# Two elementwise products move from VectorE to GpSimd, and a factor moves behind a transpose

### What is the reference?

```python
def bi_wkv(r, k, v, w, u, time_emb):          # r = x, k = v = fside
    ...                                       # forward and backward decayed sums of exp(k), exp(k) * v
    base = sigmoid(r) * (num / maximum(den, 1e-8))
    return base * (0.8 + 0.2 * tf)

def attn(x):                                  # W_in, W_decay, W_gate, W_out: 512 x 512
    inp, decay, gate = silu(x @ W_in + b), sigmoid(x @ W_decay + b), sigmoid(x @ W_gate + b)
    state = decay * state + (1 - decay) * inp # along time
    return (gate * state) @ W_out + b_out

x = x + attn(bi_wkv(x, fside, fside, w1, u1, cond))      # x: 4 x 512 x 512
x = x + moe(bi_wkv(x, fside, fside, w2, u2, cond))       # router x @ Wg, top 2 of 8 experts
```

### What does the change do?

GpSimd gets two functions. `second_out(b - 2)` multiplies the second ratio by the sigmoid; it is called inside `conditioning(b)` after the products of tile 2. `gated(b - 1)` makes the recurrence's last product, gate times state, and is called at the end of `conditioning(b)`. VectorE keeps both for the steps without conditioning. GpSimd's product has no third operand for the factor `neg_scale`, so the factor moves: ScalarE applies it while it evicts the transposed rows, and VectorE while it copies the logits out of PSUM.

```diff
+        def second_out(b):
+            pool.wait_ge(s_sig2, b + 1)
+            pool.wait_ge(s_ratio, 2 * CT * (b + 1))
+            g.tensor_tensor(sig[:], ratio2[:, bass.ds(b % 2, 1)].rearrange("p o c t -> p (o c) t"), sig[:],
+                            ALU.mult).then_inc(s_r2, 1)
+
+        def gated(b):
+            for e in range(CT):
+                pool.wait_ge(s_rec_steps, 2 * CT * b + 2 * (e + 1))
+                g.tensor_tensor(z_gate[:, e], z_gate[:, e], z_in[:, e], ALU.mult).then_inc(s_y, 1)
+
         def conditioning(b):
 
             for s in range(CT + 1):
@@ -353,6 +364,10 @@
                     newton(b * CT + (s - 1), s - 1)
                 if s < CT:
                     products(b * CT + (s + 1), (s + 1) % CT)
+                if s == 1 and at_least(b, 2):
+                    second_out(b - 2)
+            if at_least(b, 1):
+                gated(b - 1)
@@ -630,7 +645,9 @@
             act.wait_ge(s_to, 2 * TT * b + TT + i + 1)
-            a.activation(r2_rows[:, i, 0:C], row_bank(i, banks)[:], ACT.Copy).then_inc(s_ev_r2, 1)
+            act.nop(nofuse=True)
+            a.activation(r2_rows[:, i, 0:C], row_bank(i, banks)[:], ACT.Copy,
+                         scale=neg_scale[:, bass.ds(b, 1)]).then_inc(s_ev_r2, 1)
@@ -821,7 +838,7 @@
-        def recurrence(b):
+        def recurrence(b, gated_here):
@@ -829,7 +846,8 @@
                 steps.do(v.tensor_tensor_scan(z_in[:, e], z_dec[:, e], z_in[:, e], 0.0, ALU.mult, ALU.subtract))
-                v.tensor_tensor(z_gate[:, e], z_gate[:, e], z_in[:, e], ALU.mult).then_inc(s_y, 1)
+                if gated_here:
+                    v.tensor_tensor(z_gate[:, e], z_gate[:, e], z_in[:, e], ALU.mult).then_inc(s_y, 1)
@@ -841,16 +859,15 @@
         def second_out(b):
             dve.wait_ge(s_sig2, b + 1)
-            v.scalar_tensor_tensor(out=sig[:], in0=ratio2[:, bass.ds(b % 2, 1)].rearrange("p o c t -> p (o c) t"),
-                                   scalar=neg_scale[:, bass.ds(b, 1)], in1=sig[:],
-                                   op0=ALU.mult, op1=ALU.mult).then_inc(s_r2, 1)
+            v.tensor_tensor(sig[:], ratio2[:, bass.ds(b % 2, 1)].rearrange("p o c t -> p (o c) t"), sig[:],
+                            ALU.mult).then_inc(s_r2, 1)
@@ -in select
-            st.do(v.tensor_copy(logit[:], ps_logit))
+            st.do(v.tensor_scalar(logit[:], ps_logit, neg_scale[:, bass.ds(b, 1)], None, ALU.mult))
@@ -911,7 +928,7 @@
-                if tail and s == 1:
+                if tail and s == 1 and not cond:
                     second_out(b - 2)
@@ -921,7 +938,7 @@
             if gates:
-                recurrence(b - 1)
+                recurrence(b - 1, not cond)
```

### Where does the old version spend its time?

The page is one execution under the profiler, slowest core; times in us unless marked ns, Lnnn a source line. Parts: engine busy times, 40 slices in busy tenths (PEclk is TensorE's granted clock), DMA queues, the critical chain, the costliest instruction groups (busy, mean ns, idle before and its releaser), DMA issues.

```text
span 1263.7 us, 16714 instructions
## 1 busy us (share of the span) xinstructions
PE 1051.8 (83%) x5058; PEld 830.8 (66%) x5059; DVE 693.6 (55%) x1026; ACT 527.8 (42%) x845; POOL 306.5 (24%) x251
## 2 busy tenths in 40 slices
PE   1045886886899719999999999999897997999994
PEld 0022343433457519998999899889786886988883
DVE  6989899899872523334333433445454343333553
ACT  5354645835844202334233333334454333333453
POOL 4767727547530230001000200020202002000202
PEclk9998897987998759999999999999998998999997
DMA  7151150111021351114311622253535135211721
GB/s 245 39 160 34 65 182 32 67 68 66 0 82 43 145 202 68 66 67 127 89 66 66 151 101 97 103 115 133 157 130 171 66 133 140 69 66 66 189 87 20
DMA packets 63420, 125.53 MB, mean 99 GB/s; under 512 B 4726, under 2 KB 4762, under 8 KB 63384
## 3 DMA queue, kind: packets, MB, share of 16 engines
q1 hardware_dynamic: 54728, 107.91, 24.5%
q0 software_dynamic: 8656, 17.13, 6.7%
HBM read 93.04 MB, written 35.22 MB: 101 GB/s over the span
## 4 chain that ended last, share of the span: by engine, by line
PE 57%; issue 4%; ACT 1%; POOL 0%; DVE 0%; DVEq 0%; ACTq 0%; POOLq 0%
PE ps_h L1099 9%; PE ps_h L1101 9%; PE ps_y L1110 9%; PE ps_h L1100 9%; PE ps_y L1111 9%; PE ps_y L1112 9%; PE ps_t L1073 1%; POOL out_dram L1052 0%; ACT xh L1209 0%; ACT y L1216 0%; ACT w1h L1181 0%; DVE w1l L1232 0%; DVEq L1154 0%; DVE hl L1271 0%; DVEq L105 0%
## 5 line engine op out<-in xcount | busy, mean ns | idle before, releaser
L1099 PE MATMUL ps_h<-xh,w1h 128*128 128x320 f32 (+3 forms) x768 | 250.7, 326 | 38.2 <-issue 36.3
L1101 PE MATMUL ps_h<-xh,w1l 128*128 128x320 f32 (+3 forms) x768 | 246.3, 321 | 0.0
L1100 PE MATMUL ps_h<-xl,w1h 128*128 128x320 f32 (+3 forms) x768 | 246.2, 321 | 0.0
L1271 DVE SCALAR_TENSOR_TENSOR hl<-ps_h,hh 128x320 fp32r<-128x320 f32 (+1 forms) x192 | 107.0, 558 | 229.0 <-ACT hh L1205 224.3
L1052 POOL DMA_INDIRECT out_dram<-y,token x40 | 63.2, 1579 | 692.2 <-ACT y L1216 514.9
L1110 PE MATMUL ps_y<-w2h,hh 128*128 128x512 f32 (+1 forms) x528 | 206.8, 392 | 1.0 <-DVE hl L1271 1.0
L1111 PE MATMUL ps_y<-w2h,hl 128*128 128x512 f32 (+1 forms) x528 | 206.8, 392 | 0.0
L1112 PE MATMUL ps_y<-w2l,hh 128*128 128x512 f32 (+1 forms) x528 | 206.0, 390 | 0.0
L1205 ACT ACTIVATE hh<-ps_h 128x320 fp32r<-128x320 f32 (+1 forms) x192 | 94.3, 491 | 266.8 <-PE ps_h L1101 266.6
L1235 DVE TENSOR_TENSOR w2l<-raw,w2h 128x512 fp32r<-128x512 f32 x128 | 88.5, 692 | 198.0 <-ACT w2h L1184 197.1
L428 PE MATMUL ps_mm<-r1T,wm 128*128 (+1 forms) x320 | 162.3, 659 | 21.3 <-ACT z_in L590 14.4
(11 more groups left out here) (190 smaller groups left out, 1291.4 us busy)
## 6 DMA issues: line engine op xcount, KB each, us to landing
raw<-in_L_ffn_w_dram SPq DMA_DIRECT2D x64, 1024.0 KB
slots<-r_rows SPq DMA_DIRECT2D x8, 1302.5 KB, 15.2
rows<-slots SPq DMA_DIRECT2D x8, 1302.5 KB, 9.1
f_rows<-in_fside_BxSxS_dram SPq DMA_DIRECT2D x5, 1024.0 KB, 5.4
rows<-in_x_dram SPq DMA_DIRECT2D x4, 1024.0 KB, 6.2
out_dram<-x_rows SPq DMA_DIRECT2D x4, 1024.0 KB, 5.3
slots<-r_rows POOLq DMA_DIRECT2D x1, 1302.5 KB
rows<-slots SPq DMA_DIRECT2D x5, 260.5 KB, 3.9
```

The source lines that it names most:

```text
L1099: nc.tensor.matmul(o, w1h[:, j, dt, :], xh[:, dt, lo:hi], start=(dt == 0), stop=False)
L1100: nc.tensor.matmul(o, w1h[:, j, dt, :], xl[:, dt, lo:hi], start=False, stop=False)
L1101: last = nc.tensor.matmul(o, w1l[:, j, dt, :], xh[:, dt, lo:hi], start=False, stop=(dt == CT - 1))
L1271: v.scalar_tensor_tensor(out=hl[:, j % 2, lo:hi], in0=ps_h[:, bank, 0:hi - lo], scalar=0.0, in1=hh[:, j % 2, lo:hi].bitcast(F32), op0=ALU.max,
```

### What were the times without the change?

| what | value |
|---|---|
| time, median of 3 | 1264.4 us (1262.67 to 1265.08) |
| the profiled execution: time, span | 1265.84 us, 1263.7 us |
| PE busy | 1051.8 us (83%) |
| DVE busy | 693.6 us (55%) |
| ACT busy | 527.8 us (42%) |
| POOL busy | 306.5 us (24%) |

### Faster or slower?

New time over old: 1.0068, so slower.

The change made the kernel slower: 1273.34 us (median of 20 executions, 1262.36 to 1277.16) against 1263.32 us before (20 executions beside them), ratio 1.0068 with a 95% interval of 1.005 to 1.0086. The executions of the changed kernel fall into two groups, 15 at 1271 to 1277 us and 5 at 1262 to 1266, and the one that was profiled is of the second group (1264.39 us, span 1262.6). So a second trace was taken of the same code (1274.76 us, span 1273.0).

The account below looks back on a forecast made before the run. VectorE was taken to bound the kernel where the change acts, TensorE the rest. From 1264.4 us, +7 for the second output and +1 for the recurrence, less some slack, gave 1269 us, range 1260 to 1278.

Parts of the forecast that it names:

- VectorE bounds the kernel there: Conditioning stretches up to 350 us: VectorE busy 43.9 to 48.7 of each 50 us, losses delaying the expert phase one for one.
- the two engines shut each other out: VectorE beside GpSimd: on products reading SBUF twice, whoever holds the access stops the other; counted alone, 13 us off gives 1251.
- The recurrence: Three steps of four tiles, gate product on GpSimd beside the next scan: -4 us if unhindered, +7 if waiting; about even, +1.
- The second output: Second-output product on GpSimd, 4.9 us: VectorE's clamp and ratios wait, 2.6 us in each of two steps, plus later meetings; +7.
- The other term: GpSimd's six products following the second output, moved about 4 us later, meet more of VectorE's: about 1 us more each step.
- the factor costs nothing in its new place: Scale in ScalarE's row evictions and factor in VectorE's logits copy: no cost.
- The slack: Taken off the forecast sum at the 2.5 us waits, 3.4 us.
- The two terms above: Forecast changes for the recurrence, +1 us, and for the second output, +7 us.
- products that read SBUF twice: Instructions on which the prediction had VectorE and GpSimd hinder each other; the backward scan, decay in PSUM, kept 1.22 us.

### Why was the prediction right in direction, and which of its terms were off?

**Main cause.** VectorE sets the pace of the conditioning steps, and GpSimd's products make it stand longer than the work they take from it. In the three recurrences VectorE gave up 12 products of 0.692 us, which start to start took 0.61 us each (7.3 us), and got back a stall of 0.9 to 1.1 us for each tile (12.3 us) and short gaps in steps 2 and 3 (1.0 us). From its first instruction to the start of the last ratio a recurrence took 14.16, 14.82 and 14.81 us against 12.61 before, +6.0 us. With this part alone the kernel took 1269.39 us against 1263.95. In steps 2 and 3 VectorE gave up a product of 2.35 us and stood up to 4.4 us for GpSimd's of 5.0 us: with this part alone it took 1267.80 us. With both, VectorE starts the last ratio of conditioning at 364.7 us instead of 354.8, and the kernel takes 1273.3 us instead of 1263.3.

**That VectorE bounds the kernel there and its losses go through to the end: right.** In a second trace of the changed kernel (1274.8 us) VectorE was 9.9 us late at the last ratio of conditioning, TensorE 8.4 us at the first matmul of the expert phase, and the span was 9.3 us longer; the median rose by 10.0 us. That these agree to tenths is partly luck, as a trace scatters by about 1 us, and by more at that matmul: with only the factor moved it came 3.0 us earlier than before, although the kernel took the same time. For the parts alone the two agree less closely: 7.0 us at the ratio and 5.4 in the median for the recurrence's product, 4.2 and 3.9 for the second output's.

**That the two engines shut each other out, so that the 13 us taken off VectorE aren't gained: right**, and shown by moving the meeting. With GpSimd's gate products held back until VectorE ran scans whose decay is in PSUM, the recurrences took 10.2 and 10.7 us with scans of 1.224 us, and both engines ran at full speed side by side. The Trainium skill says the same in "SBUF — State Buffer", section "Who interferes with whom": a VectorE instruction with two SBUF inputs contends with a GpSimd instruction that reads SBUF, one with at most one SBUF input outside the two-port modes doesn't, and who loses blocks for the whole instruction. By that rule the traces agree: the recurrence's scan, both operands in SBUF, took 2.18 us, the backward scan, one operand in PSUM, 1.20.

**The recurrence, taken as an even bet between -4 us (the scan runs on) and +7 us (it waits), so +1: the bet was the step that failed.** The scan waits, +6.0 us. It shouldn't have been even. In the trace of before, the products with two SBUF operands stood beside GpSimd (1.76 us for 0.68), and only scans with an operand in PSUM went free (1.22 us); a scan with both operands in SBUF belonged to the first kind. A mean of two cases is a time that neither of them gives.

**The second output, +7 us: right in sign, too large.** Measured alone, 3.9 us on the median and 4.2 us at the last ratio of step 3. From the clamp to the first backward scan step 2 took 6.54 us before (199.87 to 206.41) and 7.55 after (201.04 to 208.59): 1.0 us more, where 2.6 were forecast. The forecast charged the whole 4.9 us beside a ratio of 0.68. But that ratio already stood 1.1 us for another product of GpSimd's, and that stall went away when the other product moved back; and GpSimd's product began 0.5 us ahead of the ratio (201.14 and 201.65 us). The other term, 1 us a step for what GpSimd's later products meet, came out: the two clamps of `euk` take 1.88 us instead of 0.87.

**That the second ratio must wait for the second output anyway: left out.** The second ratio writes over what GpSimd reads. With GpSimd's product cut into four, the first ratio took 1.76 us instead of 5.04, and VectorE stood 3.78 us before the second; the time was 1269.4 us against 1266.1. The access alone doesn't explain this part.

**That the factor costs nothing in its new place: right.** With only the factor moved the kernel took 1265.2 us against 1264.0, ratio 1.0004 (0.9992 to 1.0016).

**The slack, 3.4 us taken off the sum: the term that was not there.** The two terms above were off in opposite ways (+1 for +6, +7 for +4), so that their sum, 8 us, lay near the 10 us measured; that is luck. The forecast then took 3.4 us off for slack at VectorE's waits of 2.5 us for GpSimd, without saying how a loss would vanish there, and came to 5. The runs show none: those waits ahead of the first ratios total 7.4 us in 3 from 150 to 480 us before and in both traces of the changed kernel alike, and the median rose by the full 10.0 us.

### What carries over to other kernels?

Before work goes from VectorE to GpSimd, list what VectorE will run at that very time: beside instructions with two SBUF operands the two engines take turns, and a product of 0.69 us given away came back as a stall of about 1 us. It can pay only beside VectorE's work with an operand in PSUM, or where VectorE is idle, and only if the consumer can stand the later result; no kernel here gained by it: held back to such a place, the gate products went free, but the projection behind them began too late and the kernel took 1294.8 us. Look too for buffers that the moved instruction keeps occupied, since a semaphore wait of the same length may stand right behind the stall.

### What did the runs show of the hardware?

- A stall doesn't appear as idle time but inside the instruction: a ratio product of 0.68 us is shown as 5.04 us of busy VectorE. VectorE's busy time rose from 693.6 to 702.1 us while 13 us of work left it.
- Clamps that read SBUF only once wait too: the two of `euk` take 0.87 us alone and 2.90 beside GpSimd's products. So the prediction's "products that read SBUF twice" was too narrow. The Trainium skill, "SBUF — State Buffer", section "Who interferes with whom", lists `tensor_scalar` among the operations that can use two ports and then contend with GpSimd. With it the trace agrees.
- A difference of 0.04 to 0.05 us in the start goes with two patterns. In step 1 VectorE's product started first, GpSimd's stood 0.5 us, and VectorE's scan then stood 0.95 us behind it; in steps 2 and 3 GpSimd started first and VectorE's product stood 1.08 us. It isn't a sure rule: the first output of step 1 started 0.04 us ahead of GpSimd's last product (166.76 and 166.80 us) and yet stood 1.1 us, while the product took its 1.26 us. The first pattern cost 1.55 us a recurrence, the second 2.2, of which 0.5 are the short gaps of steps 2 and 3.
- An execution can lack one of TensorE's stands without a shown wait in the expert phase (29.4 us in 4 instead of 37.4 in 5). One trace of such an execution gives a span of 1262.6 us for a kernel whose median is 1273.3, below the span of before, though its conditioning ends 9 us late.
